# A transformer layer on one NeuronCore: tiles turned first, keys first, queries as three products of rounded parts

## The chip, the cores and the metric

The kernel runs on one core of one Trainium2 chip. The metric is the device time in microseconds (us) of one execution, as the median of several. A profile is one execution taken by the hardware profiler; its span reaches from the first to the last instruction.

The core has five engines with queues of their own: TensorE (PE in the rows, and PEld for its weight loads) multiplies matrices into PSUM, which has eight banks of 128 x 512 floats; VectorE (DVE), ScalarE (ACT) and GpSimd (POOL) work on SBUF and PSUM by element; SyncE (SP) issues the transfers. Each engine runs its instructions in the order written, and engines wait for one another by semaphores.

## The reference, cut to what matters

The input x has 4 batches of 256 tokens of 512 values. The change touches the first half of the layer:

```python
x = x + _layernorm(attn(_layernorm(x)))       # the part that is touched
x = x + _layernorm(ffn(_layernorm(x)))        # base, router of 8 experts, two chosen, low rank

def attn(x):                                  # 32 query heads, 8 key heads, 16 values a head
    q = rope((x @ wq).reshape(b, s, 32, 16))
    k = rope((x @ wk).reshape(b, s, 8, 16))
    v = (x @ wv).reshape(b, s, 8, 16)
    scores = q . k / 4 + causal_mask          # each key head serves four query heads
    return softmax(scores) . v @ wo
```

## The kernel before

**Tiles.** The 1,024 tokens are eight tiles of 128. Each is loaded, VectorE takes its statistics (L754, L755) and normalises it (L768, `xn_sb`), ScalarE takes the root in between (L564). TensorE turns the tile with four transposes (`turn_x`, L972) into PSUM bank 0 or 1, ScalarE copies it to `xn_t` (`copy_xnt`, L569), and `project_v` (L1011) multiplies it with wv.

**Sets.** Queries are projected in four sets: a set (half, g) is 512 tokens, two batches, by 256 columns, one of two groups of 16 heads, real and imaginary part in a PSUM bank each. The keys are a set "K" of their own. `SETS` gives the order (0,0), K, (0,1), (1,0), (1,1), `SET_BANKS` the banks. A query set takes eight full float32 products of 512 columns (L1001); the profile has two records for each of these.

**A set's way.** VectorE multiplies the set with the tables (`rope` step 0, four instructions, L802), subtracts for the real part (L810); GpSimd adds for the imaginary part (L449). Then each part is split into three bfloat16 parts: ScalarE rounds (`split_high` L587, `split_middle` L597), VectorE (L813, L819) and GpSimd (L453, L457) subtract. SyncE writes the parts to DRAM (`write_q`, six transfers, L317; `write_k`, twelve, L333) and loads them from there, spread for the scores, into one of five slots (`load_q` L349, three transfers; `load_k` L356). A load of a group (one batch and one g) waits until its set is written. `q` loads of group numbers 0 and 2 are both of set (0,0), 1 and 3 of (0,1), 4 and 6 of (1,0), 5 and 7 of (1,1).

**Order before the steps.** TensorE: four tiles, set (0,0), four tiles, K, (0,1), (1,0) and three products of (1,1). VectorE: the eight tiles, then the rotations of the first three sets in full, one after another, and step 0 of the fourth, (1,0). SyncE: write (0,0), load groups 0 and 2, write K, load keys 0 and 1, write (0,1), load group 1, keys 2 and 3, load group 3, write (1,0).

**Steps.** Then 47 or so steps run, one for each of the 32 pairs of a batch and a key head. In step n TensorE forms scores (`scores` L1050 and L1054 into bank 0, `scores_more` L1065 and L1070 into banks 1 and 2), VectorE takes the maxima over them: a short one over bank 0 (L926), a long one over banks 1 and 2 (L929). `scores_more` of a step waits for the long maximum of the step before. The maxima go by ScalarE (L707) and a small transfer (`stack_max`, L363, group 0 in step 6) back into the loaded queries, and nine steps later the scores are formed anew, turned (`scores_t`, L1096), exponentiated on ScalarE (L697, L700), masked on GpSimd (L521) and multiplied with the values (`attend`, L1111, from step 14). Group g of queries is first needed in step 4g.

Into the first steps other work is written by hand: each of steps 0 to 4 has one product of the last set (1,1) (`MATMULS_4`), steps 0 and 1 have steps 1 and 2 of the rotation of (1,0) on VectorE (`ROPE_3`), step 5 lets GpSimd rotate (1,1) (`ROTATE_4`). `scores(0)` waits for the loads of group 0, for `rope_mul` 4 (the multiplications of the first four sets) and for the value copies.

**Products of rounded parts.** The output projection (L1134) and the second half (L1159) multiply already so: a float32 operand is rounded to the chip's float32r (`wo_h` by ScalarE, L722, `attn_h`, L638), the rest is `whole - high` (`wo_l`, `attn_l` by GpSimd, L498), and three products high by high, low by high and high by low are added up in PSUM.

## Time and profile before

| | us |
|---|---|
| median of 3 runs | 246.84 (246.53 to 247.59) |
| the profiled execution | 246.51 |
| its span, first to last instruction | 244.8 |
| first scores begin (first score weights loaded) | 53.44 |
| TensorE busy over the span | 203.0 (83%) |
| VectorE busy over the span | 170.4 (70%) |

Times in the rows count from the start of the span. "x16" is the number of instructions that a row stands for; what stands in brackets is how long the engine was idle before, and what ended that. The busy shares are means over stages of very different make; the change lies before and in the first steps, up to about 66 us.

### The profile page before, as it was taken

Reading aid. Unit: us, or ns where it says so; the run is one execution under the profiler, and the core shown is the slowest. Engines: PE = TensorE matmul, PEld = TensorE weight load, DVE = VectorE, ACT = ScalarE, POOL = GpSimd, SP = SyncE. Lnnn points to the kernel's source line nnn. Section 1 sums busy time; section 2 is a strip of 40 time slices with the busy share of each in tenths; the row PEclk is TensorE's granted clock in tenths of the full one; section 3 lists DMA queues with packets and bytes.
Section 4 is the critical chain, followed back from the end, with each engine's and each line's share of the span. In section 5 each row is a group of like instructions: output and inputs, shape, how many; then the busy total and the mean of one; then the engine's idle time right before and its main releaser. Section 6 shows DMA issues by size and latency. Waiting matters only on the chain.

```text
span 244.8 us, 3790 instructions
## 1 busy us (share of the span) xinstructions
PE 203.0 (83%) x1292; PEld 123.1 (50%) x1304; DVE 170.4 (70%) x358; ACT 135.8 (55%) x238; POOL 118.6 (48%) x93
## 2 busy tenths in 40 slices
PE   0599999997968799999997698199889989998760
PEld 0484834443544444444443241015668869897650
DVE  1882517868998877786879803216898998888875
ACT  2340522313126977887757658144486496788781
POOL 8100424554095957987419621965464254423142
PEclk9999999999999999999999999569999999999995
DMA  6997159977956017774830404300341001100113
GB/s 182 349 369 282 29 158 159 277 215 143 190 162 126 4 44 180 119 167 97 169 81 5 91 7 88 65 27 9 90 91 43 3 0 43 44 12 34 43 43 129
DMA packets 22802, 26.74 MB, mean 109 GB/s; under 512 B 4224, under 2 KB 17536, under 8 KB 22016
## 3 DMA queue, kind: packets, MB, share of 16 engines
q1 hardware_dynamic: 22784, 26.51, 43.0%
q8 instruction: 10, 0.16, 0.3%
q14 instruction: 8, 0.07, 0.1%
HBM read 17.19 MB, written 6.95 MB: 99 GB/s over the span
## 4 chain that ended last, share of the span: by engine, by line
PE 43%; DVE 22%; ACT 11%; issue 10%; SPq 6%; DMA 4%; POOL 3%; POOLq 0%; ACTq 0%; DVEq 0%
PE ps L1001 10%; PE ps L1111 6%; PE ps L1096 5%; ACT L558 4%; DVE stats L754 4%; PE ps L1070 4%; PE ps L1011 3%; PE ps L1159 3%; DVE nmax L929 3%; PE ps L987 3%; SPq L378 2%; DVE nmax L926 2%; DMA x_sb<-x 2%; SPq L376 2%; DVE region_b L768 2%
## 5 line engine op out<-in xcount | busy, mean ns | idle before, releaser
L929 DVE TENSOR_REDUCE nmax<-ps 128x4 f32<-128x1024 f32 x32 | 39.1, 1223 | 10.2 <-PE ps L1070 10.0
L521 POOL TENSOR_SCALAR_AFFINE_SELECT region_a<-region_a 128x1024 f32<-128x1024 f32 x32 | 35.3, 1111 | 20.4 <-ACT region_a L700 20.1
L697 ACT ACTIVATE region_a<-ps 128x512 f32<-128x512 f32 x32 | 19.2, 600 | 26.0 <-PE ps L1096 25.6
L700 ACT ACTIVATE region_a<-ps 128x1024 f32<-128x1024 f32 x32 | 32.7, 1022 | 0.5 <-PE ps L1096 0.5
L1111 PE MATMUL ps<-region_a,v_aug 128*32 128x512 f32 x192 | 27.1, 641 | 5.1 <-POOL region_a L521 5.1
L1096 PE MATMUL ps<-region_b,kst 98*128 98x512 bf16 x96 | 27.5, 391 | 3.6 <-DMA region_b<-mrow 2.8
L1001 PE MATMUL ps<-region_a,region_c 128*128 128x512 f32 x64 | 29.0, 598 | 0.0
L926 DVE TENSOR_REDUCE nmax<-ps 128x4 f32<-128x512 f32 x32 | 21.8, 682 | 4.6 <-PE ps L1054 4.2
L558 ACT ACT_TABLE_LOAD x17 | 21.8, 1283 | 1.1 <-PEq L1255 0.8
L564 ACT ACTIVATE std<-mv,eps_sb 128x1 f32<-128x1 f32 x32 | 9.4, 293 | 23.3 <-DVE mv L755 23.1
L1070 PE MATMUL ps<-kst,region_b 96*128 96x128 bf16 x256 | 19.6, 219 | 1.4 <-DVE nmax L929 0.8
L449 POOL TENSOR_TENSOR region_a<-region_a 128x512 f32<-128x512 f32 x4 | 6.5, 1630 | 28.3 <-DVE region_a L802 28.3
L508 POOL TENSOR_TENSOR region_b<-x_sb,region_b 128x512 f32<-128x512 f32 x7 | 9.0, 1280 | 22.9 <-ACT region_b L627 22.9
L1070 PEld LDWEIGHTS ps<-kst,region_b 96*128 96x128 bf16 x256 | 17.0, 98 | 5.5
L513 POOL TENSOR_TENSOR x_sb<-x_sb,region_b 128x512 f32<-128x512 f32 x8 | 10.2, 1278 | 18.0 <-ACT region_b L627 18.0
L1001 PEld LDWEIGHTS ps<-region_a,region_c 128*128 128x128 f32 x64 | 11.6, 190 | 12.8 <-issue 12.8
L802 DVE TENSOR_TENSOR region_a<-ps,region_c 128x512 f32<-128x512 f32 x16 | 9.9, 683 | 10.3 <-PE ps L987 5.5
L277 DVE COPY o_sb<-ps 128x512 f32<-128x512 f32 x6 | 4.1, 690 | 17.7 <-PE ps L1111 17.7
L1096 PEld LDWEIGHTS ps<-region_b,kst 98*128 98x128 bf16 x96 | 7.6, 99 | 17.1 <-ACT region_a L700 4.2
L1159 PE MATMUL ps<-wcat_h,xn_h 128*128 128x324 f32 x64 | 11.5, 322 | 5.5 <-ACT xn_h L644 5.4
L754 DVE BATCH_NORM_STATS2 stats<-x_sb 128x6 f32<-128x512 f32 x16 | 11.0, 687 | 7.1 <-DMA x_sb<-x 6.0
L493 POOL TENSOR_TENSOR attn_t<-attn_t,rden_bc 128x1024 f32<-128x1024 f32 x4 | 9.5, 2369 | 11.5 <-DMA rden_bc<-r_scr 11.5
(102 smaller groups left out, 424.7 us busy)
## 6 DMA issues: line engine op xcount, KB each, us to landing
q_scr<-region_c SPq DMA_DIRECT2D x24, 128.0 KB, 2.5
region_b<-q_scr SPq DMA_DIRECT2D x8, 384.0 KB, 5.0
x_sb<-x SPq DMA_DIRECT2D x8, 256.0 KB, 6.3
region_b<-q_scr SPq DMA_DIRECT2D x8, 256.0 KB, 5.6
attn_t<-o_sb SPq DMA_DIRECT2D x32, 64.0 KB, 2.3
rden_bc<-r_scr SPq DMA_DIRECT2D x8, 256.0 KB, 3.2
out<-region_b SPq DMA_DIRECT2D x8, 256.0 KB, 2.1
kst<-k_scr SPq DMA_DIRECT2D x8, 192.0 KB, 3.2
```

Of the source, the lines that this page charges most:

```text
L521: pool.affine_select(out=blocks, in_=blocks, compare_op=ALU.is_ge, fill=0.0, base=0, pattern=[[0, 2], [0, REP], [1, P]], channel_multiplie ...
L558: nc.scalar.activation(unused[:, k, t:t + 1], eps_sb[:, 0:1], (ACT.Exp, ACT.Sqrt)[k])
L697: nc.scalar.activation(probs[:, u % PRING, 0, :], ps[:, 3, :], ACT.Exp, scale=float(HEAD_DIM) ** -0.5).then_inc(exp_done, 1)
L700: nc.scalar.activation(probs[:, u % PRING, 1:3, :], ps[:, 4:6, :], ACT.Exp, scale=float(HEAD_DIM) ** -0.5).then_inc(exp_done, 1)
L754: link(nc.vector.bn_stats(stats[:, k, t, :], src))
L926: nc.vector.tensor_reduce(nmax[:, gi % 2, 0, heads], ps[:, 0, :].rearrange("p (r k) -> p r k", r=REP), AX.X, ALU.max, negate=True).then_in ...
L929: nc.vector.tensor_reduce(nmax[:, gi % 2, 1, heads], ps[:, 1:3, :].rearrange("p a (r k) -> p r a k", r=REP), AX.XY, ALU.max, negate=True). ...
L1001: last = nc.tensor.matmul(ps[:, SET_BANKS[i][ri], :], wq_sb[:, c, col:col + P], xn_t[:, c, half * HALF:(half + 1) * HALF], start=(c == 0), ...
L1070: last = nc.tensor.matmul(ps[:, 1 + kt, r * P:(r + 1) * P], qst[0:SROWS, slot, h, P:2 * P], kst[0:SROWS, slot, k, kt * P:(kt + 1) * P], st ...
L1096: last = nc.tensor.matmul(ps[:, 3 + j, :], kst[0:TROWS, slot, k, kt * P:(kt + 1) * P], qst[0:TROWS, slot, k * REP:(k + 1) * REP, qt * P:(q ...
L1111: last = nc.tensor.matmul(ps[32 * j:32 * j + 32, 6 + qt, :], v_aug[:, 2 * b + kt, g * GROUP_KV + j, :], probs[:, u % PRING, qt + kt, :], s ...
L1159: last = nc.tensor.matmul(ps[:, 4 + 2 * (t % 2) + hf, 0:CATH], act_part[:, t % 2, c, :], w[:, c, hf * CATH:(hf + 1) * CATH], start=(term = ...
```

## The change

- **Loads.** Tile 1 is issued second, ahead of the identity; tile 2 ahead of wv; then all other tiles, then wk, the first half of wq, the tables and the second half. The load of wcat (1.3 MB) leaves the start and is issued in SyncE's step 9, after a wait for all projections, as `wq_h` lies in `wcat_sb` until then.
- **Order.** TensorE turns all eight tiles with their value products (the last value product after the keys), then the sets are K, (0,0), (0,1), (1,0) and the first nine products of (1,1), with other banks: the third set's results can stay in banks 6 and 7.
- **Query products.** ScalarE rounds x (`xn_h`, in two halves of 4 x 512 columns) and wq (`wq_h`, in two halves of 4 x 256), VectorE forms `xn_l` (two subtractions), GpSimd `wq_l` (two). A set is now 24 products of float32r in place of 8 of float32. Each of the first five steps has three of the last set.
- **Rotation of (1,0).** Its multiplications move from ahead of the steps into step 0, the other two pieces into steps 1 and 2; `scores(0)` waits for three sets' multiplications instead of four, the first attention product for the fourth.
- **SyncE.** Write K, write (0,0), load keys 0, group 0, keys 1, write (0,1), load group 1, group 2, keys 2 and 3, group 3, write (1,0).

```diff
-ROPE_3 = {0: 1, 1: 2}
-MATMULS_4 = (1, 1, 1, 1, 1)
+ROPE_3 = {0: 0, 1: 1, 2: 2}
+MATMULS_Q = 3 * 2 * KC
+MATMULS_4 = (3, 3, 3, 3, 3)
+WCAT_STEP = 9
...
+        wq_l = over("wq_l", [P, KC, DIM], "region_c", 0)
+        wq_h = over("wq_h", [P, KC, DIM], "wcat_sb", 0)
+        xn_h = over("xn_h", [P, KC, TOKENS], "attn_t", 0)
+        xn_l = [over("xn_l0", [P, KC, HALF], "region_b", 8192), over("xn_l1", [P, KC, HALF], "o_sb", 0)]
...
-        SETS = [(0, 0), "K", (0, 1), (1, 0), (1, 1)]
-        SET_BANKS = [(2, 3), (4, 5), (6, 7), (2, 3), (4, 5)]
+        SETS = ["K", (0, 0), (0, 1), (1, 0), (1, 1)]
+        SET_BANKS = [(2, 3), (4, 5), (0, 1), (6, 7), (4, 5)]
...
             sp.dma_start(x_sb[:, 0, :], x[0:P, :]).then_inc(x_loaded[0], 16)
+            sp.dma_start(x_sb[:, 1, :], x[P:2 * P, :]).then_inc(x_loaded[1], 16)
             sp.dma_start(ident_sb[:, :], ident).then_inc(ident_loaded, 16)
+            sp.dma_start(x_sb[:, 2, :], x[2 * P:3 * P, :]).then_inc(x_loaded[2], 16)
             sp.dma_start(wv_sb[:, :, :], wv.rearrange("(c p) n -> p c n", p=P)).then_inc(wv_loaded, 16)
...
-            write_q(0)
-            load_q(0)
-            load_q(2)
             for part in range(PARTS):
                 for half in range(2):
                     write_k(part, half)
+            write_q(1)
             load_k(0)
+            load_q(0)
             load_k(1)
             write_q(2)
             load_q(1)
+            load_q(2)
             load_k(2)
             load_k(3)
             load_q(3)
...
+                if n == WCAT_STEP:
+                    sp.wait_ge(proj_psum, len(SETS))
+                    sp.dma_start(wcat_sb[:, :, :], wcat.rearrange("(c p) n -> p c n", p=P)).then_inc(late_loaded, 16)
...
+            for g in range(2):
+                cols = slice(g * 256, (g + 1) * 256)
+                pool.wait_ge(wq_high, g + 1)
+                pool.tensor_tensor(wq_l[:, :, cols], wq_sb[:, :, cols], wq_h[:, :, cols].bitcast(F32), ALU.subtract)\
+                    .then_inc(wq_low, 1)
...
-            sqrt(0, 4)
-            copy_xnt(3)
-            for t in range(5, TILES):
-                sqrt(0, t)
+            copy_xnt(TILES - 1)
+            high_of_x(0)
+            high_of_wq(0)
             copy_v(0)
-            for t in range(4, TILES):
-                copy_xnt(t)
-            split_high(0)
-            split_middle(0)
+            high_of_x(1)
+            high_of_wq(1)
             copy_v(1)
-            for i in range(1, 4):
+            for i in range(4):
                 split_high(i)
                 split_middle(i)
...
+            for half in range(2):
+                cols = slice(half * HALF, (half + 1) * HALF)
+                dve.wait_ge(xn_high, half + 1)
+                nc.vector.tensor_tensor(xn_l[half][:, :, :], xn_t[:, :, cols], xn_h[:, :, cols].bitcast(F32),
+                                        ALU.subtract).then_inc(xn_low, 1)
...
-            rope(3, 0)
...
-            turn_and_project_v(0)
+            for t in range(TILES):
+                turn_x(t)
+                if t >= 1:
+                    project_v(t - 1)
             project(0)
-            turn_and_project_v(4)
+            project_v(TILES - 1)
...
-                    pe.wait_ge(rope_mul, 4)
+                    pe.wait_ge(rope_mul, 3)
```

In `project` a query set runs, for each of the two banks, four products `wq_h` by `xn_h` and four `wq_l` by `xn_h`, and at the end, behind a wait for `xn_l`, four `wq_h` by `xn_l` for each bank.

## Rows read from the trace of the kernel before

**Rows 1.** The page, part 4: the chain that ended last, by line, shares of the span.

```profile
PE ps L1001 10%; PE ps L1111 6%; PE ps L1096 5%; ACT L558 4%; DVE stats L754 4%; PE ps L1070 4%; PE ps L1011 3%; PE ps L1159 3%; DVE nmax L929 3%; PE ps L987 3%; SPq L378 2%; DVE nmax L926 2%; DMA x_sb<-x 2%; SPq L376 2%; DVE region_b L768 2%
```

**Rows 2.** The chain's pieces in order of time: start us, length us, what.

```profile
1.25 0.42 SPq L286
...
2.19 4.71 DMA x_sb<-x
...
16.88 6.87 PE ps L1001 x16
...
27.85 1.90 PE ps L1011 x16
```

**Rows 3.** Transfers issued in 0.5 to 8 us: tile, count, KB each, us to landing.

```profile
region_c<-wv SPq DMA_DIRECT2D x1, 256.0 KB, 3.4
```

**Rows 4.** Timeline of TensorE, first products: start us, length us, engine, line, tile.

```profile
8.61 1.09 PE L972 MATMUL ps<-ident_sb,region_b 128*128 128x128 f32 x4 [8.61 <-DVE region_b L768]
...
29.67 7.09 PE L987 MATMUL ps<-region_a,region_c 128*64 128x512 f32 x32
36.69 16.57 PE L1001 MATMUL ps<-region_a,region_c 128*128 128x512 f32 x38
```

**Rows 5.** Timeline, 40 to 53 us, VectorE and GpSimd in two rotations.

```profile
41.94 1.16 POOL L453 TENSOR_TENSOR region_a<-region_a,region_c 128x512 f32<-128x512 f32 x1 [0.79 <-ACT region_c L587]
...
42.45 1.19 DVE L819 TENSOR_TENSOR region_c<-region_a,region_c 128x512 bf16<-128x512 f32 x1 [0.75 <-ACT region_c L597]
...
43.86 2.48 DVE L802 TENSOR_TENSOR region_a<-ps,region_c 128x512 f32<-128x512 f32 x4 [0.22 <-PE ps L1001]
...
50.73 2.48 DVE L802 TENSOR_TENSOR region_a<-ps,region_c 128x512 f32<-128x512 f32 x4
50.95 1.16 POOL L457 TENSOR_TENSOR region_c<-region_a,region_c 128x512 bf16<-128x512 f32 x1 [0.79 <-ACT region_c L597]
```

**Rows 6.** Groups of instructions by line and form: count, busy us, mean ns of one.

```profile
L498 POOL TENSOR_TENSOR attn_l<-attn_t,attn_h 128x1024 fp32r<-128x1024 f32 x4 | 9.5, 2380 | 3.3 <-ACT attn_h L638 3.3
...
L638 ACT CAST attn_h<-attn_t 128x1024 fp32r<-128x1024 f32 x3 | 3.1, 1036 | 0.0
```

**Rows 7.** Timeline, 53 to 70 us: the first steps.

```profile
53.44 0.10 PEld L1050 LDWEIGHTS ps<-mask_bf,ident_bf 128*128 128x128 bf16 x1 [1.00 <-DMA kst<-k_scr]
...
54.78 1.23 DVE L929 TENSOR_REDUCE nmax<-ps 128x4 f32<-128x1024 f32 x1
...
57.28 0.69 DVE L813 TENSOR_TENSOR region_a<-region_a,region_c 128x512 f32<-128x512 f32 x1 [0.69 <-ACT region_c L587]
...
62.97 1.22 DVE L929 TENSOR_REDUCE nmax<-ps 128x4 f32<-128x1024 f32 x1 [0.28 <-PE ps L1070]
...
67.28 1.23 DVE L929 TENSOR_REDUCE nmax<-ps 128x4 f32<-128x1024 f32 x1
...
69.44 1.23 DVE L929 TENSOR_REDUCE nmax<-ps 128x4 f32<-128x1024 f32 x1 [0.34 <-PE ps L1070]
```

**Rows 8.** Timeline of SyncE's issues, 40 to 57 us.

```profile
40.69 8.39 SPq L333 DMA_DIRECT2D k_scr<-region_c  x12
...
50.31 3.39 SPq L317 DMA_DIRECT2D q_scr<-region_c  x6
55.55 1.26 SPq L349 DMA_DIRECT2D region_b<-q_scr  x3
```

**Rows 9.** Transfers issued at 35.3 to 36 and at 55.5 to 56.9 us.

```profile
region_b<-q_scr SPq DMA_DIRECT2D x1, 128.0 KB, 6.0
...
region_b<-q_scr SPq DMA_DIRECT2D x1, 128.0 KB, 6.6
```

**Rows 10.** A later piece of the chain: twelve products of rounded parts.

```profile
214.91 2.77 PE ps L1134 x12
```

**Rows 11.** Two idle stretches of TensorE; the third figure from the end is the granted clock.

```profile
138.86:141.28 2.42, 0.01 (x3) 0.01 (x1) 1.81 (x2) 0.66 (x2) 2.26 (x2) 1.00 0.38 115
153.00:158.07 5.07, 0.00 (x1) 0.00 (x1) 1.56 (x1) 1.02 (x1) 4.94 (x4) 0.55 0.27 46
```

65 lines of the change are left out of this document (40 added, 25 removed).

## The prediction

> **What bounds the kernel now.** I read the page's chain first: its largest line is L1001, the query projection, with 10% of the span [rows 1]. A share that large invites the sum "cheaper query products, shorter kernel", so I looked next at the stage in which the line stands, in the chain's pieces in order of time: the tiles' turns and value products, the query products of set (0,0) from 16.88, the second half of the turns [rows 2]; then, in TensorE's timeline, the key products at 29.67 and 16.57 us of query products without a gap [rows 4]. Up to 53.3 us TensorE is the path, without a gap from 29.67 on. What is to be seen then is what else ends there. The first score weights are loaded at 53.44, and the row names the load of the keys as what released them [rows 7]; the third set's multiplications on VectorE, 50.73 and 2.48 long, end at 53.21, and the first scores wait for these too [rows 5]. Three things end within a few tenths of a microsecond. Taking work from TensorE moves the first scores only as far as the other two come forward.
>
> Behind that, the first steps are VectorE's. From one long maximum (L929) to the next is 2.155 us in steps 3 and 4, which hold a projection product each (62.97 to 67.28), and 2.16 in step 5, which has none [rows 7]: the next long product waits for the maximum before it, not for TensorE's throughput. All later work hangs on these steps by semaphores, so I carry a shift of step 3 to the end at full size.
>
> **The change, part by part.** First the time of the first scores, then the first steps.
>
> Tiles. Tile 1 is now the second transfer. It landed at 6.90 (2.19 and 4.71), and the first turn came at 8.61 [rows 2, 4]. The transfer of wv, of the same size and issued third, took 3.4 us [rows 3], so I take 1.25 (the time of the second issue, ident's) + 3.4 = 4.65, that is 2.25 earlier; with one transfer fewer in front 0.5 may go off, with its old 4.71 it is 1.3 more. The first turn is then at 6.35. The turns and value products of four tiles took 16.88 - 8.61 = 8.27 us, of the other four 29.67 - 23.75 = 5.92; one value product of half of 1.90 now stands behind the keys [rows 2, 4]: 13.24. The key products, 36.69 - 29.67 = 7.02, run from 19.6 to 26.6.
>
> Rounding. ScalarE rounds x and wq behind its last tile copy, about 19.3. 1,024 columns cost 1.04 us [rows 6], 2,048 at most 2.07: with 2.07 + 1.04 + 1.04 (four value copies of 128 columns, at most) + 2.07 the second half of x is rounded by 25.5. VectorE subtracts 2,048 columns, for which the four multiplications of 512 give 2.48 [rows 5]; GpSimd takes 2.38 for each half of wq [rows 6]. Do these two hold each other up? VectorE's subtraction at 42.45 reads two SBUF inputs; it started 0.65 us before GpSimd's of 41.94 ended, and took 1.19 us, where the same 512 columns took 0.69 elsewhere [rows 5, 7]: most of the overlap is added. GpSimd's first half, ready at 22.5, would wait for VectorE until 23.9, run to 26.3, and hold VectorE's second half from 25.5 to 26.3. That half ends at 28.0 without this and at 28.8 with it, both after the products' end. As ScalarE's sum is an upper one, I begin the key rotation at 28.2, with 26.6 and 28.8 as ends. The Trainium skill ("SBUF — State Buffer", "Who interferes with whom") says that GpSimd and a VectorE instruction with two SBUF inputs share a port, and whoever starts first keeps it for its whole instruction. By that the sum would be 0.6 us longer, by no holding 0.2 shorter; the row of 1.19 speaks for the rule.
>
> Rotations and loads. A set's rotation holds VectorE for 50.73 - 43.86 = 6.87 us back to back, and its last part leaves GpSimd 50.95 + 1.16 - 43.86 = 8.25 after the start [rows 5]. Set (0,0), first before, comes second: 28.2 + 6.87 + 8.25 = 43.3, its last write issued by 43.9. SyncE gets there at the same time. The old key rotation began at 36.77 (43.86 less 0.22 idle less 6.87), the twelve key writes 3.92 later, 8.39 long, and six query writes take 3.39 [rows 5, 8]: 28.2 + 15.7 = 43.9. The load waits 55.55 - 53.70 = 1.85 for the writes to land [rows 8]: 45.75. Its third transfer is issued 0.85 later and landed 6.0 and 6.6 us after its issue [rows 9]: 6.85 to 7.45, I take 7.1. Queries are there at 52.8. TensorE is early: a rounded product is 0.23 (twelve in 2.77 [rows 10]) against 0.87 (two of the 38 records in 16.57 [rows 4]), and 26.6 + 0.95 + 81 x 0.23 is 46.2. **So the first scores come at 52.8 instead of 53.44, 0.6 us earlier**; 51.0 and 53.8 are the ends, 50.5 and 55.1 with tile 1's landing.
>
> First steps. Step 0 now begins with the whole third rotation still to do. Its multiplications, 2.48 us [rows 5], stood before the first scores, when VectorE had nothing else; now they stand between the maxima of steps 0 and 1. From the end of step 0's long maximum (56.01) to the start of step 3's (62.97) VectorE was idle for 0.69, waiting for ScalarE in the rotation, and 0.28, waiting for the scores [rows 7]. The first stays, the second is used up: **2.48 - 0.28 = 2.2 us later**, 2.5 if nothing is used up. And VectorE stands idle from about 49 to 53 in front of this, when set 3 has been projected since 44. From step 3 the pitch is 2.155 again; three rounded products (0.69) for one full (0.87) save nothing there.
>
> Clock. TensorE, without a gap so far, would be idle from 46.2 to 52.8. The trace has one idle stretch near that size, 5.07 us long, and the granted clock's mean over it is 0.55, so it went down to the lower level (1.2 GHz is 0.50) for most of it; in an idle 2.42 us it stayed at 1.00, 2.4 GHz [rows 11]. From the first score weights to step 0's long maximum was 1.34 us, 53.44 to 54.78 [rows 7], products almost throughout, as the short maximum lies beside them. At 1.2 GHz they take twice their time, so 0 to 1.34 more; I take 1.0. The products of steps 1 and 2 hide beneath the third rotation.
>
> What I cost at nothing. The load of (0,0)'s second batch now follows that of (0,1), and is used in step 8, after 73 us. (0,1) has its last part at 28.2 + 2 x 6.87 + 8.25 = 50.2, its writes land behind the first load at about 53.5, and its own load by 61; step 4 wants it near 65. The wcat load, 1.3 MB, is issued at SyncE's step 9 behind a wait met since step 4; behind it stand the second group's maxima rows (step 10), whose bytes follow it through the transfer engines, and every later send. Those rows are used in step 13, three pitches or 6.5 us after their issue [rows 7] and four after wcat's; were wcat slower than that, it would cost up to 3. The waits for late weights (step 15) and of the first attention product (step 14) come long after what they wait for.
>
> **Sum**: 246.51 (the profiled run; its span is 244.8, and the runs' median is 0.33 above it) - 0.6 + 2.2 + 1.0 = **249.1 us**.
>
> **The rivals.**
> 1. *TensorE's saving decides, and the kernel is faster.* The place is the landing of (0,0)'s first load; a microsecond there is one at the end. It decides from first scores at 50.3 on, with the clock kept. All early ends together are 50.5; with a write's landing 0.5 shorter they come at 50.0: 249.1 - 2.8 - 1.0 = 245.3. For it: 10% of the chain. Against: two rotations of 6.87 stand in a row whatever TensorE does, and it also needs the clock to hold through an idle 4 us. Chance 0.12.
> 2. *It comes out even.* The clock holds, as it did for 2.42 us, and the first scores come 1 us sooner than I say: 249.1 - 1.0 - 1.0 = 247.1. Chance 0.25.
> 3. *The queues.* wcat's bytes stop the maxima rows, or (0,1)'s load comes after step 4 is ready for it: 251.5. Against it the margins above. Chance 0.08.
> 4. *The rounded products are no cheaper than half of a full one.* 81 at 0.43 end at 62.4, and the first scores wait until then: 246.51 + 9.0 + 2.2 = 257.7. L1134's row speaks against it. Chance 0.02.
>
> **How the numbers follow.** The forecast has 0.53, with a range of its own from 247.9 to 250.3. A difference below 0.5% (1.2 us) can't be told from none in this kernel. Faster, below 245.6: rival 1, 0.12. Within, up to 248.1: rival 2 and the forecast's low edge, 0.30. Slower: 0.58. For 8 in 10 the range reaches down into rival 2 and up over the late ends: 246.0 to 250.6.
>
> **What would show it.** The first turn near 6.4 us; the key products ended near 26.6 and the key rotation 0 to 2 later; the first score weights near 52.8, released by a load of queries; TensorE without work for 5 to 6 us before, and a granted clock of 0.50 there; step 3's long maximum near 65.6. The forecast is wrong if that load lands before 50.5, or if the third rotation's multiplications cost the steps much less than 2.2.

## The result and the profile after

| | before | after |
|---|---|---|
| median of ten runs, us | 246.69 (242.94 to 248.39) | 248.52 (247.91 to 249.90) |
| the profiled execution, us | 246.51 | 248.35 |
| its span, us | 244.8 | 246.6 |
| first turn / first score weights, us | 8.61 / 53.44 | 7.75 / 53.39 |
| long maximum of step 0 / of step 3, us | 54.78 / 62.97 | 55.74 / 65.92 |

The changed kernel is slower: ratio 1.0164, interval 1.0114 to 1.0215. In a second set of twelve runs the median was 248.03 beside 246.87 for the kernel before, ratio 1.0074 (1.0033 to 1.0115). A ratio leaves out the runs that lie well above a kernel's fastest; the kernel before scatters by 5 to 7 us within a set and the changed one by 2 to 3, so that more of the former's upper runs are left out, and I give the medians beside each ratio. By them the change costs 1.2 to 1.8 us. Forecast were 249.1 and a range of 246.0 to 250.6: the median lies in it; 246.84 times the first ratio is 250.9, 0.3 above its end.

The chain by line (the page's part 4) has lost what was its largest line before [rows 1]: the query products (now L1042) stand in it no longer.

```profile
PE ps L1150 5%; PE ps L1132 5%; DVE stats L780 4%; ACT L577 4%; PE ps L1106 4%; DVE nmax L960 4%; PE ps L1198 3%; DVE region_a L834 3%; PE ps L1051 3%; DVE region_b L794 3%; DMA region_b<-q_scr 2%; SPq L388 2%; DVE nmax L957 2%; SPq L386 2%; PE ps L1101 2%
```

And yet the first scores stand where they stood [rows 7]. Three places of the timeline show where the saving went (start us, length us, engine, line, operation, tiles; in brackets the idle time before and what ended it). GpSimd works on SBUF tiles alone in all of them; PSUM (`ps`) is read by VectorE and ScalarE. The first turn, GpSimd, VectorE and TensorE:

```profile
2.96 4.36 POOL L454 MEMSET kst<- 2x5120 bf16 x1
...
5.38 2.22 DVE L794 TENSOR_SCALAR region_b<-x_sb,mv,rstd 128x512 f32<-128x512 f32 x1
...
8.50 0.55 DVE L794 TENSOR_SCALAR region_b<-x_sb,mv,rstd 128x512 f32<-128x512 f32 x1
...
7.75 1.08 PE L1003 MATMUL ps<-ident_sb,region_b 128*128 128x128 f32 x4 [7.75 <-DVE region_b L794]
```

Tile 1 has come 2.5 us earlier (its statistics begin at 4.42 where they began at 6.92). Behind them VectorE normalises tile 0, and the instruction that takes 0.55 us for the next tile takes 2.22 here: it ends 0.28 us after GpSimd has filled the ones of `kst`.

The key products and the rounding beside them, TensorE, VectorE and GpSimd:

```profile
20.91 7.09 PE L1018 MATMUL ps<-region_a,region_c 128*64 128x512 f32 x32
...
22.61 2.29 DVE L818 TENSOR_TENSOR xn_l<-region_a,xn_h 128x2048 fp32r<-128x2048 f32 x1 [3.12 <-ACT xn_h L594]
25.96 3.34 DVE L818 TENSOR_TENSOR xn_l<-region_a,xn_h 128x2048 fp32r<-128x2048 f32 x1 [1.05 <-ACT xn_h L594]
29.23 2.47 DVE L834 TENSOR_TENSOR region_a<-ps,region_c 128x512 f32<-128x512 f32 x4
...
23.60 7.97 POOL L459 TENSOR_TENSOR wq_l<-region_c,wq_h 128x1024 fp32r<-128x1024 f32 x2 [16.28 <-ACT wq_h L598]
```

VectorE's second subtraction takes 3.34 us where the first takes 2.29, GpSimd's two 7.97 together where an undisturbed one took 2.38 [rows 6]; the key rotation begins 1.2 us behind the last key product (20.91 + 7.09 = 28.00). One by one GpSimd's two take 3.55 us from 23.60 and 4.48 from 27.09, and each of the three that start beside a running one ends 2.1 to 2.3 us behind that one's end (27.15 behind 24.91, 29.30 behind 27.15, 31.57 behind 29.30), about its own length: whoever started second waited for the whole instruction of the other. It is the rule that the prediction gave a price of 0.6 us.

The first steps, TensorE and then VectorE:

```profile
47.60 0.39 PE L1042 MATMUL ps<-xn_h,wq_h 128*128 128x512 f32 x1
53.79 0.63 PE L1090 MATMUL ps<-kst,region_b 96*128 96x128 bf16 x4 [5.80 <-DMA region_b<-q_scr]
...
55.74 1.22 DVE L960 TENSOR_REDUCE nmax<-ps 128x4 f32<-128x1024 f32 x1 [0.59 <-PE ps L1106]
56.89 2.47 DVE L834 TENSOR_TENSOR region_a<-ps,region_c 128x512 f32<-128x512 f32 x4
...
62.38 0.69 DVE L845 TENSOR_TENSOR region_a<-region_a,region_c 128x512 f32<-128x512 f32 x1 [0.69 <-ACT region_c L616]
...
65.92 1.22 DVE L960 TENSOR_REDUCE nmax<-ps 128x4 f32<-128x1024 f32 x1
```

TensorE is done with the sets' products by 48 and idle for 5.80 us, until a load of queries; the third set's multiplications stand between the maxima of steps 0 and 1. The granted clock (third figure from the end) in stretches from the idle time on:

```profile
48.00:53.70 5.70, 0.00 (x0) 0.13 (x2) 1.19 (x1) 0.98 (x2) 2.26 (x2) 0.82 1.05 201
53.70:55.00 1.30, 1.21 (x9) 0.93 (x9) 0.54 (x1) 0.00 (x0) 0.00 (x0) 0.50 1.13 337
55.00:57.30 2.30, 2.30 (x11) 1.45 (x10) 1.71 (x3) 0.00 (x0) 0.00 (x0) 0.50 0.31 77
57.30:60.00 2.70, 2.37 (x17) 1.57 (x15) 2.70 (x6) 0.00 (x0) 0.56 (x1) 0.79 1.04 194
```

By step 3 the changed kernel is 65.92 - 62.97 = 2.95 us behind: -0.05 at the first score weights, +1.01 from there to step 0's long maximum (2.35 us for 1.34), +1.99 from there to step 3 (10.18 for 8.19). At the end of the span it is only 1.8 behind. The experiments take these terms one by one, and then the stretch in which a microsecond comes back.

### The profile page after: what moved, and what is told of

It reads as the page before. It is cut to its first block, busy times and chain, and to the rows that moved or that the text cites. A ratio compares the mean times of both kernels' runs of the same rounds, so it can differ in the third digit from the quotient of the medians.

```text
span 246.6 us, 3862 instructions
## 1 busy us (share of the span) xinstructions
PE 200.0 (81%) x1323; PEld 130.8 (53%) x1336; DVE 178.2 (72%) x360; ACT 141.4 (57%) x242; POOL 126.8 (51%) x95
## 4 chain that ended last, share of the span: by engine, by line
PE 29%; DVE 29%; ACT 13%; issue 10%; DMA 7%; SPq 6%; POOL 5%; POOLq 0%; DVEq 0%; ACTq 0%
PE ps L1150 5%; PE ps L1132 5%; DVE stats L780 4%; ACT L577 4%; PE ps L1106 4%; DVE nmax L960 4%; PE ps L1198 3%; DVE region_a L834 3%; PE ps L1051 3%; DVE region_b L794 3%; DMA region_b<-q_scr 2%; SPq L388 2%; DVE nmax L957 2%; SPq L386 2%; PE ps L1101 2%
## 5 line engine op out<-in xcount | busy, mean ns | idle before, releaser
L1150 PE MATMUL ps<-region_a,v_aug 128*32 128x512 f32 x192 | 26.2, 623 | 5.1 <-POOL region_a L540 5.1
L1106 PE MATMUL ps<-kst,region_b 96*128 96x128 bf16 x256 | 20.1, 222 | 1.1 <-DVE nmax L960 0.9
L1106 PEld LDWEIGHTS ps<-kst,region_b 96*128 96x128 bf16 x256 | 17.6, 100 | 5.8 <-issue 0.5
L1090 PE MATMUL ps<-kst,region_b 96*128 96x128 bf16 x128 | 12.9, 224 | 7.9 <-DMA region_b<-q_scr 5.8
L532 POOL TENSOR_TENSOR x_sb<-x_sb,region_b 128x512 f32<-128x512 f32 x8 | 10.2, 1278 | 16.9 <-ACT region_b L653 16.9
L616 ACT CAST region_c<-region_a 128x512 bf16<-128x512 f32 x8 | 4.9, 619 | 22.2 <-DVE region_a L842 20.6
L1086 PEld LDWEIGHTS ps<-mask_bf,ident_bf 128*128 128x128 bf16 x32 | 3.1, 98 | 26.5 <-issue 12.7
L459 POOL TENSOR_TENSOR wq_l<-region_c,wq_h 128x1024 fp32r<-128x1024 f32 x2 | 8.0, 4013 | 16.3 <-ACT wq_h L598 16.3
```

What stands on the lines that cost most here:

```text
L1090: last = nc.tensor.matmul(ps[:, 0, r * P:(r + 1) * P], qst[0:SROWS, slot, h, 0:P], kst[0:SROWS, slot, k, 0:P], start=False, stop=(r == REP ...
L1106: last = nc.tensor.matmul(ps[:, 1 + kt, r * P:(r + 1) * P], qst[0:SROWS, slot, h, P:2 * P], kst[0:SROWS, slot, k, kt * P:(kt + 1) * P], st ...
L1150: last = nc.tensor.matmul(ps[32 * j:32 * j + 32, 6 + qt, :], v_aug[:, 2 * b + kt, g * GROUP_KV + j, :], probs[:, u % PRING, qt + kt, :], s ...
```

## The experiments

For each kernel stand below the starts of the long maxima of four steps and of the first residual addition on GpSimd (the end of the attention's part, L513 in the rows before, L532 after), and all its runs. All in us.

| kernel | first score weights | step 3 | 9 | 20 | 28 | residual | median (lowest to highest) | ratio, interval |
|---|---|---|---|---|---|---|---|---|
| before | 53.44 | 62.97 | 75.92 | 104.56 | 126.41 | 169.16 | 246.69 (242.94 to 248.39) | |
| e8_before, the same again | 53.75 | 63.28 | 76.23 | 104.88 | 127.69 | 169.92 | 248.40, one run | |
| after | 53.39 | 65.92 | 78.86 | 107.50 | 129.35 | 170.86 | 248.52 (247.91 to 249.90) | 1.0164 (1.0114 to 1.0215) |
| e11_after, the same again | 53.35 | 65.87 | 78.81 | 107.46 | 129.31 | 170.41 | 248.03 (246.30 to 249.08) | 1.0074 (1.0033 to 1.0115) |
| e1_ones_later | 52.75 | 65.27 | 78.20 | 106.95 | 128.79 | 172.80 | 248.26 (245.02 to 249.95) | 1.0094 (1.0035 to 1.0152) |
| e2_rotation_before | 53.02 | 63.57 | 77.56 | 106.20 | 128.06 | 169.60 | 248.96 (247.14 to 250.44) | 1.0126 (1.0066 to 1.0185) |
| e3_busy | 53.82 | 65.32 | 78.89 | 107.80 | 129.65 | 172.29 | 249.32 (247.12 to 252.32) | 1.0073 (1.0031 to 1.0115) |
| e4_full | 52.88 | 64.37 | 77.31 | 106.99 | 129.43 | 171.06 | 247.21 (244.28 to 253.17) | 0.9982 (0.9929 to 1.0034) |
| e9_x_later | 54.51 | 67.03 | 79.97 | 108.62 | 130.47 | 172.98 | 248.84 (247.45 to 249.90) | 1.0134 (1.0091 to 1.0178) |
| e5_three | 52.72 | 62.24 | 77.53 | 106.63 | 128.49 | 170.49 | 248.93 (247.75 to 249.54) | 1.0128 (1.0073 to 1.0183) |
| e10_queue | 52.63 | 63.25 | 76.19 | 107.32 | 129.17 | 171.20 | 245.85 (244.08 to 249.88) | 0.9980 (0.9931 to 1.0028) |
| e6_full_two | 50.75 | 60.27 | 74.65 | 103.71 | 126.08 | 169.59 | 247.41 (246.09 to 248.69) | 1.0076 (1.0016 to 1.0135) |
| e7_before_tiles | 51.02 | 60.55 | 73.50 | 102.14 | 123.99 | 163.65 | 245.16 (241.98 to 246.10) | 0.9915 (0.9831 to 0.9999) |
| e12_tiles, the same again | 51.58 | 61.11 | 74.06 | 102.70 | 124.55 | 167.49 | 244.99 (241.19 to 246.11) | 0.9886 (0.9821 to 0.9951) |
| e13_after_late | 53.15 | 65.67 | 78.62 | 107.26 | 129.11 | 169.07 | 245.81 (244.12 to 247.17) | 1.0064 (1.0020 to 1.0108) |
| e14_before_late | 54.19 | 63.72 | 76.68 | 105.70 | 127.55 | 167.26 | 244.27 (243.12 to 245.58) | 1.0017 (0.9981 to 1.0052) |
| e15_tiles_late | 51.93 | 61.46 | 76.47 | 105.46 | 127.41 | 166.98 | 242.57 (239.10 to 245.75) | 0.9892 (0.9782 to 1.0003) |

The medians of the kernel before in the sets that these ratios refer to lay between 246.45 and 247.43. That the ratio of e14 is 1.0017 at a median 2.2 us below that of before is the effect named above.

Two of the terms can be read cleanly in all these profiles. From the first score weights to step 0's long maximum it is 1.32 to 1.34 us where the granted clock is 1.00 and 2.35 where it is 0.50; from there to step 3's it is 8.19 or 8.20 with the third rotation's multiplications ahead of the steps and 10.17 or 10.18 with them in step 0 (9.30 in e10_queue, whose clock is low from 59.8 to 63.2).

### The terms up to step 3, one by one

**The ones.** GpSimd's filling of `kst` waits until VectorE has made its constants, behind the eight tiles:

```diff
+            pool.wait_ge(bf_const, 2)
             pool.memset(kst[SROWS:TROWS, :, :, :], 1.0).then_inc(pool_const, 1)
```

> One thing differs from the changed kernel: GpSimd writes the ones into kst only after VectorE is done with the tiles (it waits for bf_const 2), instead of from 2.96 to 7.32 us. Theory: the first normalisation of VectorE (2.22 us at 5.38 instead of 0.55) stood still until GpSimd's memset ended; it should take 0.55 here, the first turn come at about 6.1 to 6.4 instead of 7.75, the first score weights about 1.4 earlier (52.1 to 52.4), step 3's long maximum at about 64.5 instead of 65.92, and the time be 1.0 to 1.7 us below the changed kernel's. Rival: the first tile's normalisation waits for something else (the landing of tile 1, the root on ScalarE), or the loads of the queries set the first scores whatever comes before; then the first score weights stay at 53.5 to 53.8 and the time at 248.5.

The first turn came at 5.93 instead of 7.75, the row of the profile:

```profile
5.93 1.09 PE L1004 MATMUL ps<-ident_sb,region_b 128*128 128x128 f32 x4 [5.93 <-DVE region_b L795]
```

So the memset had held the normalisation. Of 1.82 us there, 0.92 are left at the key products (they start at 19.99) and 0.65 at step 3. How much of these is the memset's isn't sure, as the tiles scatter too: e2_rotation_before and e3_busy leave the ones alone and have their key products at 20.24 and 20.17. The whole time shows nothing of it.

**The third rotation.** All of the third query set's multiplications stand ahead of the steps again:

```diff
-ROPE_3 = {0: 0, 1: 1, 2: 2}
+ROPE_3 = {0: 1, 1: 2}
...
+            rope(3, 0)
```

> One thing differs from the changed kernel: the third rotation's four multiplications stand ahead of the steps again (as in the kernel before), the other two pieces in steps 0 and 1. Theory: VectorE is idle from about 49.7 to 54.4 there and set (1,0) is projected by 45.9, so the multiplications cost nothing there; from step 0's long maximum to step 3's is 7.0 to 7.3 us instead of 10.2 (start to start 55.74 to 65.92; before 8.19), step 3's long maximum at about 63.9, the time 1.8 to 2.2 us below the changed kernel's, 246.5. Rival: the low clock of TensorE, so far hidden beneath these multiplications, comes out in steps 0 to 2 and takes most of it back: gain under 1 us. Rival: they hide in other waits of the steps, gain under 0.5 us.

Step 3 came 2.35 us earlier (63.57). Of this, 0.37 was there at the first score weights already, so the move costs some 2.0, what the pair showed (1.99). But the whole time, 248.96, isn't shorter: at step 9 only 1.30 of the 2.35 are left, and the row that took the rest is a wait that the changed kernel doesn't have:

```profile
76.03 0.82 PE L1133 MATMUL ps<-region_b,kst 98*128 98x512 bf16 x3 [1.27 <-DMA region_b<-mrow]
```

**The clock.** 26 products of constants, whose results nobody uses, fill TensorE's idle time ahead of the first scores:

```diff
+            pe.wait_ge(bf_const, 2)
+            for j in range(26):
+                nc.tensor.matmul(ps[:, 2, :], ident_bf[:, :], mask_bf[:, :, :].rearrange("p r k -> p (r k)"),
+                                 start=True, stop=True)
```

> The changed kernel with 26 more products on TensorE (mask times identity, into a bank that nothing reads before it is written anew) between the last query product ahead of the steps and the first scores: they fill about 5.6 of the 6 us in which TensorE is idle. Nothing else changes. Theory: the granted clock stays at 1.00 through the first scores; from the first score weights to step 0's long maximum is 1.3 us instead of about 2.0, step 3's long maximum is 0.5 to 0.8 us earlier, and the time 0.5 to 0.8 below the changed kernel's, if the clock's phase later on is the same. Rival: the low clock hides behind VectorE and the loads, and nothing is gained (within 0.3 at step 3).

The granted clock stayed at 1.00 up to step 1, and from the first score weights to step 0's long maximum it was 1.33 us again for 2.35: all of the clock's 1.0 us came back. The first score weights came 0.43 later, though (53.82), as the writes of the queries ahead of their load took SyncE 4.76 us to issue instead of 3.37; why isn't shown. So step 0's long maximum came at 55.15 for 55.74, and step 3's at 65.32: 0.6 us. The stretches of its profile:

```profile
48.00:53.00 5.00, 4.88 (x23) 2.00 (x21) 0.88 (x1) 0.62 (x1) 1.49 (x2) 1.00 1.02 183
53.00:55.00 2.00, 1.17 (x15) 0.94 (x15) 0.52 (x1) 0.00 (x0) 0.00 (x0) 1.00 1.16 298
...
60.00:62.00 2.00, 1.48 (x11) 1.18 (x11) 1.31 (x3) 0.87 (x2) 0.10 (x1) 0.57 1.10 197
```

The fall came later instead, at 60.3 to 63.7 us, behind a stretch beneath the third rotation in which TensorE had little to do (0.38 us of 58 to 60), and the time was no shorter.

**The rounded products.** Here the queries are full float32 products again, without the rounding of x and wq; all else is as in the changed kernel (the core of the edit):

```diff
-MATMULS_Q = 3 * 2 * KC
-MATMULS_4 = (3, 3, 3, 3, 3)
+MATMULS_Q = 2 * KC
+MATMULS_4 = (1, 1, 1, 1, 1)
...
-                        last = nc.tensor.matmul(ps[:, SET_BANKS[i][ri], :], w[:, c, col:col + P], xn,
-                                                start=(term == 0 and c == 0), stop=(term == 2 and c == KC - 1))
+                        last = nc.tensor.matmul(ps[:, SET_BANKS[i][ri], :], wq_sb[:, c, col:col + P],
+                                                xn_t[:, c, half * HALF:(half + 1) * HALF],
+                                                start=(c == 0), stop=(c == KC - 1))
```

> The changed kernel's order, with the query products in full float32 again: no rounding on ScalarE, no subtractions on VectorE and GpSimd, 8 products of 0.87 us for a set instead of 24 of 0.23, one product in each of the first five steps. Theory: TensorE was not what the first scores waited for; the key rotation begins with the end of the key products, 28.0 instead of 29.23, the loads land 1.0 to 1.4 earlier, TensorE is busy until about 52 and its clock stays high; first score weights at 52.2 to 52.8, step 3's long maximum 1.5 to 2 earlier than in the changed kernel, time 246.5 to 247. Rival: the cheaper products are what keeps the changed kernel from being slower still; in full float32 TensorE ends the path again, the first scores come at 54.5 or later and the time is 249.5 or more.

```profile
28.93 23.34 PE L1017 MATMUL ps<-region_a,region_c 128*128 128x512 f32 x54
53.11 0.39 PE L1066 MATMUL ps<-kst,region_b 96*128 96x128 bf16 x4 [0.84 <-DMA region_b<-q_scr]
```

TensorE works until 52.27, 4.3 us longer, and still the first scores come 0.5 us earlier. The rounding no longer holds the key rotation, which starts at 28.12 for 29.23. The rotation of (0,0) behind it gains nothing, 36.00 for 36.02: it now waits for its own products.

```profile
36.00 2.48 DVE L819 TENSOR_TENSOR region_a<-ps,region_c 128x512 f32<-128x512 f32 x4 [1.05 <-PE ps L1017]
```

The scores' products run at the full clock: 1.33 us from the first score weights to step 0's long maximum, as before [rows 7], in place of 2.35. Step 3 is 1.55 us earlier than in the changed kernel. So the 10% of the chain that the rounded products were to take away [rows 1] was worth less than nothing here. They do bring set (0,0) forward by the 1.05 us of that wait, and the rounding's hold of the key rotation takes it away again; what they save behind this set bought idle time and the lower clock, as the queries' load bounds the first scores. The whole time, 247.21, is about that of the kernel before. Together with the ones and the rotation undone as well, step 3 comes at 60.27, 2.7 us ahead of the kernel before, but two waits for rows of maxima (1.43 and 1.37 us) follow, the residual is 0.4 behind, and the time, 247.41, isn't shorter:

> The order of the changed kernel with full float32 query products (no rounding, no subtractions), the ones written late and the third rotation's multiplications ahead of the steps. Theory: tiles and keys first is worth something by itself, the rounded products are not. TensorE is the path again: key products end at 27.0, then 23.3 us of query products, first scores at 51.5 to 52.0 (53.44 before), step 3's long maximum at 61.0 to 61.7 (62.97 before, 65.92 changed), 1.5 us ahead of the kernel before until the maxima rows meet the loads. Time 245 to 246.5, one microsecond or more below the kernel before in the mean. Rival: loads and rotations (rotation of (0,0) after the keys') hold the first scores at 52.8 as in the full kernel alone; then step 3 is at 62.2 or later and the time is that of the kernel before.

**The rounding hold.** VectorE's subtraction for the second half of x stands behind the second rotation:

```diff
-            for half in range(2):
+            def low_of_x(half):
...
+            low_of_x(0)
...
             for i in range(3):
+                if i == 2:
+                    low_of_x(1)
```

> The changed kernel with one instruction group moved: VectorE's subtraction for the second half of the rounded tokens (3.34 us in the changed kernel's trace, beside GpSimd's rounding of the queries' weights) stands behind the second key rotation and no longer ahead of the first. Theory that this hold set the start of the key rotation: it starts at about 28.0 us, where the key products end, and not at 29.23; the key writes, the load of the keys and the first score weights come about 1.2 us earlier (52.2 and not 53.4), and so does the long maximum of step 3 (64.7 and not 65.9); the whole time falls by 0 to 1.2 us, as the later waits let it. Rival, that the key rotation hangs on something else or that TensorE then waits for the late half: the start of the first score weights stays within 0.4 us of 53.4.

The key rotation started at 28.03, as expected; but the first score weights came at 54.51 and not at 52.2. The collision had only moved. VectorE's subtraction now lay beside GpSimd's last part of query set (0,0), the one that the first load waits for; first e9_x_later, then e11_after:

```profile
41.61 2.28 DVE L818 TENSOR_TENSOR xn_l<-region_a,xn_h 128x2048 fp32r<-128x2048 f32 x1
...
41.94 2.98 POOL L476 TENSOR_TENSOR region_c<-region_a,region_c 128x512 bf16<-128x512 f32 x1 [0.80 <-ACT region_c L626]
```

```profile
42.84 1.17 POOL L476 TENSOR_TENSOR region_c<-region_a,region_c 128x512 bf16<-128x512 f32 x1 [0.80 <-ACT region_c L626]
```

That part ends at 44.92 for 44.01, although its set's rotation began 0.9 us earlier; SyncE gets to the loads 0.64 us later, and the third transfer of the load lands 6.8 us after its issue for 6.2. So both halves of the reading hold: the rounding does set the start of the key rotation, and of two subtractions side by side the later one waits (it ends 1.0 us, about its own 1.17, behind VectorE's end of 43.89). The 1.2 us were not to be had in this place.

### All three undone, and what step 9 takes back

e5_three has the ones later, the rotation ahead of the steps, and 24 products in the idle time.

> The changed kernel with three edits at once: the ones written into kst after the tiles, the third rotation's multiplications ahead of the steps, and 24 idle-time products on TensorE before the first scores. Theory: the three shares seen alone (0.65 from the ones, 2.35 from the rotation, 0.6 from the clock, all at step 3) stand one behind the other on the path, so step 3's long maximum comes at 62.2 to 62.8 instead of 65.92; but the first maxima rows then meet the transfers of the queries in the queue (with the rotation alone TensorE waited 1.3 us for them at step 9), so at step 9 only 2 to 2.5 us of 3.6 are left, and the time is 246 to 247 against 248.5 of the changed kernel. Rival: the shares overlap (all three hide the same wait for the load), step 3 not before 63.5. Rival: all of it is given back at step 9, time as the changed kernel's.

Step 3 came at 62.24, 3.68 us earlier than in the changed kernel: 0.67 at the first score weights, 1.02 from there to step 0, 1.99 from there to step 3. And at step 9 it is only 1.33 ahead, and the median, 248.93, isn't below that of the changed kernel. The wait there has grown to 1.75 us:

```profile
75.19 1.02 PE L1139 MATMUL ps<-region_b,kst 98*128 98x512 bf16 x3 [1.75 <-DMA region_b<-mrow]
```

The rows of maxima of group 0, 8 KB in two transfers, are issued in step 6 and wanted in step 9. They land 1.9 us after their issue in the kernel before, 2.7 in the changed one, 4.3 in e2_rotation_before and 5.0 here. The views of the transfers in these stretches, before and e5_three:

```profile
region_b<-mrow SPq DMA_DIRECT2D x2, 8.0 KB, 1.9
```

```profile
region_b<-mrow SPq DMA_DIRECT2D x2, 8.0 KB, 5.0
```

From 68 to 72 us the sixteen transfer engines are busy to 0.48 in the kernel before and to 0.97 here: the change issues the load of group 2 at about 57 us, where the kernel before did so at about 36, and all that follows in the queue, group 3's load and the writes of (1,0), comes later by it; those writes take 5.80 us to issue where they took 4.34. So I moved group 3's loads behind the maxima rows, and the load of wcat one step back:

```diff
-WCAT_STEP = 9
+WCAT_STEP = 10
...
-            load_k(3)
-            load_q(3)
...
+                if n == MAX_LAG:
+                    load_k(3)
+                    load_q(3)
```

> The kernel that undid the ones, the rotation and the idle together (e5_three), with SyncE's loads for group 3 and the fetch of the weight matrix of the output each moved one step later, so that the small rows of maxima don't stand behind them. Theory that the early starts were given back in that queue: TensorE's wait at step 9 for the rows of maxima (1.75 us in e5_three) falls below 0.4 us, the long maximum of step 9 stands at about 75.5 us and not at 77.53, and the whole time comes about 2 us below that of e5_three, near 246.5. Rival, that the order of the loads isn't the cause: the wait at step 9 stays above 1 us, or comes back in the same size at step 12, with the time within 0.7 us of e5_three.

The wait at step 9 went, step 9 came at 76.19 in spite of a step 3 that was 1 us later, the rows landing in 1.9 us again; and a wait of 2.17 us for the next rows of maxima, which now landed 6.0 us after their issue, appeared at step 12:

```profile
85.76 0.82 PE L1140 MATMUL ps<-region_b,kst 98*128 98x512 bf16 x3 [2.17 <-DMA region_b<-mrow]
```

That is the rival's place and size: by step 20 nothing was won (107.32 for 106.63). Nevertheless its median is 3 us below that of e5_three. The profile fell on one of its longest runs, 248.32, so what its short runs do differently isn't shown.

### The tiles alone

e7_before_tiles is the kernel before with two things: the changed kernel's order for the loads of tiles 1 and 2, and the ones later. The order of turning and of the sets stays (in the expectations of e12 and e15 I call this the order of turning, which is wrong; it is the order of the loads).

```diff
+            sp.dma_start(x_sb[:, 1, :], x[P:2 * P, :]).then_inc(x_loaded[1], 16)
             sp.dma_start(ident_sb[:, :], ident).then_inc(ident_loaded, 16)
+            sp.dma_start(x_sb[:, 2, :], x[2 * P:3 * P, :]).then_inc(x_loaded[2], 16)
...
+            pool.wait_ge(bf_const, 2)
```

> The kernel before with only the new order of the tiles' transfers (tile 1 second, tile 2 ahead of wv) and the ones written into kst after the tiles; sets, products and rotations as before. Theory: the first turn comes at 5.9 instead of 8.61, but TensorE starts on the low clock and VectorE waits once or twice for tiles, so the query products begin 0.9 to 1.5 us earlier than 16.88; TensorE, the rotation and the loads of the keys hang on one another there, so the first scores move as much, to 52.0 to 52.6, and the time is 0.8 to 1.5 us below the kernel before's in the mean. Rival: the ones written at 18.7 to 23 us or the later first half of wq hold something else up, and the first scores stay at 53.4.

> The kernel before with the changed kernel's order of turning alone (all tokens are turned first) and GpSimd's ones behind the load of the tables, queries as whole products and all rotations ahead of the steps: the same kernel as e7_before_tiles, again. If the order of turning and the earlier start are worth what e7's profile showed (each mark up to step 20 about 2.4 us earlier than before), the ratio is again 0.99 to 0.992 with its whole interval below 1. Rival, that e7 was a lucky phase: the ratio lies at 0.996 or above.

The first turn comes at 6.09 and 6.16; up to step 20 everything is 1.9 to 2.4 us earlier than in the first profile of before. Here, where TensorE has no gap, most of the 2.5 us arrives at step 3 (2.42 and 1.86), and the kernel is faster than both: 0.9915 and 0.9886. The two edits weren't tried apart.

### What scatters between steps 28 and 32

e8_before and e11_after are second profiles of the two kernels; what I expected of them:

> The kernel before once more, for a second profile: its times spread from 243 to 250 us. Theory: up to step 25 it is the same within 0.3 us as in the first profile (first score weights at 53.4, step 3's long maximum at 63.0), and what differs is behind it: how long the granted clock stays at 0.50 after TensorE's waits (first profile: 158.07 to 163.2, 5.1 us) and whether the waits for the maxima rows near 128 to 141 us bring a low stretch of their own. Rival: the transfers at the start differ, and the first scores come at another time.

> The changed kernel, nothing altered: a second profile and a second set of times. If the cost is that of the mechanisms seen by step 3, the marks up to step 20 repeat within 0.3 us and the ratio to the kernel before lies between 1.005 and 1.015. If most of the first comparison was the phase in which the clock and VectorE's small instructions happened to fall, the ratio lies below 1.005.

The changed kernel repeats itself within 0.05 us up to step 28. The two profiles of before keep a distance of 0.31 up to step 20, and then part. What is to be seen there is clearest in the two profiles of e7's kernel, which agree in step from 3 to 28 and then differ by 3.2 us by step 31. First e7_before_tiles, then e12_tiles; VectorE's two small instructions that split the maxima, and GpSimd's first multiplication of the attention by its divisors:

```profile
125.25 0.18 DVE L942 CAST nmax_p<-nmax 128x32 bf16<-128x32 f32 x1
125.46 0.19 DVE L943 TENSOR_TENSOR nmax_p<-nmax,nmax_p 128x32 bf16<-128x32 f32 x1
...
125.56 2.35 POOL L496 TENSOR_TENSOR attn_t<-attn_t,rden_bc 128x1024 f32<-128x1024 f32 x1 [5.83 <-DMA rden_bc<-r_scr]
```

```profile
125.81 2.31 DVE L942 CAST nmax_p<-nmax 128x32 bf16<-128x32 f32 x1
128.15 1.02 DVE L943 TENSOR_TENSOR nmax_p<-nmax,nmax_p 128x32 bf16<-128x32 f32 x1
...
125.73 2.35 POOL L496 TENSOR_TENSOR attn_t<-attn_t,rden_bc 128x1024 f32<-128x1024 f32 x1 [5.44 <-DMA rden_bc<-r_scr]
```

GpSimd's instruction waits for a transfer. In the first it begins 0.1 us after VectorE's second instruction has begun, and holds neither; in the second it begins 0.1 us ahead of the first one, and then VectorE's 0.18 us become 2.31, and the 0.19 behind it 1.02: 0.37 us for 3.33. Of the 3.2 us, 2.1 stand at step 29. Meanwhile TensorE waits for VectorE's maxima, and behind this wait its granted clock falls, which it doesn't in the first profile; e12_tiles:

```profile
130.23 0.39 PE L1053 MATMUL ps<-mask_bf,ident_bf 128*128 128x512 bf16 x1 [2.60 <-DVE nmax L929]
131.40:134.80 3.40, 3.40 (x21) 1.27 (x21) 1.72 (x2) 1.58 (x3) 1.10 (x1) 0.50 0.23 37
```

The other 1.1 us come between steps 29 and 31, across this stretch. In the changed kernel the pair stood at 130.61 and took 1.81 and 1.02, in before at 127.67, and only the second was held (2.28). Which it is hangs on tenths of a microsecond. The Trainium skill ("SBUF — State Buffer", "Who interferes with whom") counts casts and `tensor_scalar`, too, among the VectorE instructions that can take the port shared with GpSimd, not only those with two SBUF inputs; these rows agree, and the 2.22 us of the first tile agree as well, beside a memset.

To take the chance away, GpSimd's multiplication waits for the split of step 28, and its first subtraction for the attention's low part for the split of step 32, in three kernels:

```diff
             def divide(b):
+                if b == 0:
+                    pool.wait_ge(nmax_split, 7)
...
             def attn_low_part(b):
+                if b == 0:
+                    pool.wait_ge(nmax_split, 8)
```

> The changed kernel with two waits on GpSimd: its first multiplication of the attention by its divisors starts only when VectorE has split the maxima of step 28, and its first subtraction for the attention's low part only when those of step 32 are split. Theory that VectorE's small instructions are held by these two: both stay under 0.5 us (changed kernel: 1.81 + 1.02 us at step 28, 2.32 us at step 32), step 31's long maximum comes 2.5 us earlier than 139.46 (near 137.0), and the time falls by 2 to 4 us to 244.5 to 246.5. Rival, that the later stretch is bounded by something else: the marks move but the time stays within 0.7 us of 248.

> The kernel before with the same two waits on GpSimd. Theory: the small instructions at steps 28 and 32 stay under 0.5 us in every run, so that the scatter of the times narrows (from 243 to 249.6 to some 3 us) and the median falls to that of its lower runs or below, 242 to 244.5; the changed kernel with the waits then lies 2 to 3 us behind it, which is what the step 3 marks say. Rival: the scatter stays as wide, and the time within 0.7 us of 246.8.

> The fastest kernel so far (the kernel before with all tokens turned first and the ones set later) with the same two waits on GpSimd. Theory: step 28 to step 31 takes 9.0 us as in e7_before_tiles and not 12.2 as in e12_tiles, and the time lies 1.5 to 4 us below 245, at 241 to 243.5, a ratio of 0.976 to 0.988. Rival: it stays within 0.7 us of 245.

All the pairs are short now (in e13_after_late step 31 comes at 138.32, 1.1 us earlier than in the changed kernel, where I expected 2.5). From e14_before_late, steps 28 and 32:

```profile
128.80 0.18 DVE L943 CAST nmax_p<-nmax 128x32 bf16<-128x32 f32 x1
129.02 0.19 DVE L944 TENSOR_TENSOR nmax_p<-nmax,nmax_p 128x32 bf16<-128x32 f32 x1
...
138.02 0.35 DVE L943 CAST nmax_p<-nmax 128x32 bf16<-128x32 f32 x1
138.40 0.19 DVE L944 TENSOR_TENSOR nmax_p<-nmax,nmax_p 128x32 bf16<-128x32 f32 x1
```

The pair of step 32 was held in all other profiles (2.31 to 2.34 us), in e7_before_tiles too, so it is the one of step 28 that counts. From step 28 to the first residual addition these three take 39.96, 39.71 and 39.57 us, and e7_before_tiles, where chance left the pair of step 28 free, 39.66; the two profiles of before took 42.75 and 42.23, the two of after 41.51 and 41.10. Both kernels gain 2.2 us by the median, and the runs of the kernel before lie within 2.5 us where they spread over 6.7 in the same set without the waits. With the chance gone, the change costs 245.81 - 244.27 = 1.54 us, less than the 2 to 3 that I expected; the means differ by 1.40, with an error (95%) of 0.6.

e15_tiles_late is the fastest of all, 242.57, though with six runs of wide scatter. Its profile, of its longest run, shows one more cost that comes and goes: a stretch at the lower clock in steps 6 to 9, and with it 15.01 us from step 3 to step 9 where e14_before_late takes 12.96, which uses up nearly all of the 2.26 by which it led at step 3. The clock fell at 68.7 us without an idle stretch ahead of it; why isn't shown.

```profile
64.00:68.00 4.00, 3.29 (x32) 1.85 (x30) 3.61 (x7) 1.07 (x2) 2.31 (x2) 1.00 0.98 242
68.00:72.00 4.00, 2.89 (x20) 2.08 (x19) 2.92 (x3) 1.64 (x2) 4.00 (x5) 0.59 0.32 82
72.00:76.00 4.00, 3.77 (x22) 2.29 (x23) 2.87 (x6) 0.80 (x2) 1.12 (x1) 0.55 0.90 176
```

## Why the prediction came out as it did

**The direction and the mechanisms were right.** The first scores don't follow TensorE, the load of (0,0) releases them, the third rotation costs the first steps two microseconds, and the clock falls ahead of them. The sum made for step 3 was +2.6; it was +2.95 in the first pair of profiles and +2.59 in the second (65.87 - 63.28). That the median, 248.52, lies close to the forecast 249.1 is luck all the same: the first scores came half a microsecond later than I had them, and the later stretch gave back one that I hadn't.

**First scores, -0.6 forecast, -0.05 found.** The first step that failed is that of the tiles. Tile 1 landed even earlier than I had it, and the first turn came at 7.75 instead of 6.35. I had looked at the port of GpSimd and VectorE only for the rounding, and not at the 4.36 us memset that had stood at 2.96 in the kernel before as well, where no normalisation was ready that early. e1_ones_later shows it: 5.93.

**The rounding and the key rotation, 28.2 forecast, 29.23 found.** The key products ended at 28.0 instead of 26.6, as they began 1.3 us later (20.91 for 19.6). The hold that I had weighed came, with 1.05 us on the second half of x, and the rotation began 0.4 us above my upper end of 28.8. I counted the hold as a half-microsecond on VectorE; the later instruction waited for the whole rest of the earlier one, and that also took 3.2 us of GpSimd (7.97 for two of 2.38), without harm.

**Rotations and loads, 24.6 forecast, 24.2 found.** From the key rotation to the first score weights I had 28.2 to 52.8; it was 29.23 to 53.39. From the load's first issue (46.47) to the first score weights it was 6.9 us for an assumed 7.1, and a rotation takes 6.79 for 6.87. The terms of this part missed by half a microsecond, and in my favour.

**The third rotation, +2.2 forecast.** +1.99 in the pair, some 2.0 in e2_rotation_before. Right.

**The clock, +1.0 forecast.** +1.01 in the pair; e4_full, without the idle time, and e3_busy, with it filled, need 1.33 us there as before. Right.

**Carried to the end at full size: this step failed.** At step 28 the first pair is still 2.94 apart, at the first residual 1.70, at the end of the span 1.8. I had taken all later work as hanging on step 3 by semaphores of fixed length. It hangs also on whether VectorE's small instructions meet GpSimd's long ones, on how full the transfer engines are and on the clock. In the first pair both kernels paid at step 28 (2.28 us before, 1.81 and 1.02 after), which gives nothing back between them. Of the 1.24 us given back from there to the residual most is the clock's: the kernel before had it low for 5.13 us of TensorE's work behind the idle stretch of [rows 11], the changed kernel for 3.35; before, then after:

```profile
158.07:163.20 5.13, 5.13 (x20) 0.69 (x20) 0.69 (x1) 1.62 (x2) 2.71 (x3) 0.50 0.26 65
```

```profile
160.85:164.20 3.35, 3.35 (x15) 0.57 (x19) 0.69 (x1) 0.60 (x1) 2.04 (x2) 0.50 0.40 97
```

At half speed 1.8 us less of this is an estimated 0.9 us given back. With the meeting on VectorE taken away in both kernels, 1.5 of the 2.5 us of step 3 (its mean over the three profiles of each kernel, those with the waits among them) arrive in the medians. So up to 1 us is given back behind step 3 even then, or 0.4 by step 3 of these two profiles alone (65.67 - 63.72 = 1.95). They give 1.56 at step 28 and 1.81 at the residual, but 0.27 at the end, and that of e14 is of its longest run, so it isn't settled where.

The meeting may also tell why the first ratio, 246.84 x 0.0164 = 4.0 us, is so much more than the 1.8 of the medians. That ratio sets the changed kernel beside the shorter runs of the kernel before. With the waits all runs of the latter are about as short as those (e14_before_late, 1.0017), while the changed kernel falls from 248.03 to 245.81. The likely reading is that the shorter runs of the kernel before are those in which the pair of step 28 is free, and that the changed kernel hardly ever has it free: beside them it pays the 1.5 us of its first steps and the meeting's 2.2, and the latter is a term that my sum did not have. No profile of a short run of the kernel before was taken, so this is argued and not shown.

**The rivals.** None took place. The first scores at 53.39 are far from the 50.3 at which TensorE's saving would decide. The maxima rows did not stop the changed kernel, but the margin was thinner than I had it: those of the second group landed in 4.3 us for 1.9, and TensorE waited 0.28 us for them. As soon as the first steps became shorter, in e2, e5 and e6 (and by 0.86 us in e3), the first group's rows came too late, so that part of the margin was the third rotation's own delay. I had looked for the traffic in wcat and costed the load of group 2 at nothing. The first group's rows were held without wcat, which is issued behind them (at 76.41 in e5_three); for the second group's, 4 us behind wcat in the changed kernel (81.62 and 77.51), the runs don't separate the two.

**What the prediction lacked** is the scatter. Three times of the kernel before, within 1.1 us, looked to me like a kernel that repeats itself; the other runs go from 242.3 to 250.7 (one of 349.0 left out), and a ratio made from a part of them moves by a percent.

## What to carry to other kernels

A large share of one line in the chain is worth its saving only if nothing else ends there: look for what ends within a microsecond of it, and undo the neighbours one by one, as here loads, two rotations and a rounding. When a transfer is brought forward, look which instruction will now run earlier and what runs on the engine that shares its port at that time, a memset at the start included. When times of one kernel scatter, compare two of its own profiles mark by mark until they part; a long instruction on one engine that starts by chance beside a short one on another can be ordered with a wait, which here took 2.2 us off the median of either kernel.
